# One program block for the queries and the attention of a layer, with the first attention steps among the queries' groups

**Profile.** One profiled execution on the slowest core, in us unless ns is written; L12 is line 12 of the kernel. 1 busy time (PEld: TensorE's weight loads), 2 busy tenths in 40 slices (PEclk: granted clock), 3 DMA queues, 4 the chain that ended last, 5 costly groups with the idle time before them and its releaser, 6 DMA issues. The chain is left out here.

```text
span 1724.3 us, 41500 instructions
## 1 busy us (share of the span) xinstructions
PE 1490.8 (86%) x15371; PEld 1076.2 (62%) x15371; DVE 1080.5 (63%) x3571; ACT 817.9 (47%) x1907; POOL 889.4 (52%) x920
## 2 busy tenths in 40 slices
PE   0739999999999499999994549999999999719997
PEld 0316787877877266666662217777777777507776
DVE  4727777778877255555545527777777777425663
ACT  2315666666665322222221216666666666414442
POOL 1335877777776200000002237778898888733332
PEclk9869999999999699999997769999999999859999
DMA  7645555445551222221215564565666564043440
GB/s 219 209 119 99 113 107 103 101 98 109 108 99 39 61 61 61 61 69 60 60 41 150 179 123 97 116 116 115 120 122 122 118 119 72 24 144 125 143 152 19
DMA packets 221673, 180.01 MB, mean 104 GB/s; under 512 B 70187, under 2 KB 215024, under 8 KB 221481
## 3 DMA queue, kind: packets, MB, share of 16 engines
q1 hardware_dynamic: 215848, 167.69, 42.2%
q0 software_dynamic: 5632, 9.78, 1.9%
HBM read 95.86 MB, written 48.49 MB: 84 GB/s over the span
## 5 line engine op out<-in xcount | busy, mean ns | idle before, releaser
L1116 ACT ACTIVATE probs_a<-bank 125x448 f32<-125x448 f32 x768 | 384.4, 540 | 17.1 <-PE bank L963 8.0
L746 POOL TENSOR_TENSOR probs_a<-probs_a,mask_keep 125x448 int32<-125x448 int32 x256 | 285.3, 1137 | 99.2 <-ACT probs_a L1116 99.0
L1288 DVE CUSTOM_DVE_ANT_0 masked_scores_a<-bank,mask_add_a 112x375 bf16<-112x375 f32 x512 | 262.4, 543 | 113.1 <-PE bank L934 108.7
L746 POOL TENSOR_TENSOR probs_a<-probs_a,keep_a 125x448 int32<-125x448 int32 x256 | 286.1, 1136 | 73.3 <-ACT probs_a L1116 71.4
L1288 DVE CUSTOM_DVE_ANT_0 masked_scores_a<-bank,mask_add 112x375 bf16<-112x375 f32 x512 | 260.5, 546 | 71.1 <-PE bank L934 67.6
L934 PE MATMUL bank<-k_stack_a,q_stack_a 96*128 96x375 f16 x1024 | 292.1, 326 | 8.6 <-DMA k_stack_a<-k_low_a 3.8
L963 PE MATMUL bank<-q_stack_a,k_stack_a 97*128 97x224 f16 x1536 | 252.8, 259 | 6.8 <-DMA q_stack_a<-max_t_a 5.9
L963 PEld LDWEIGHTS bank<-q_stack_a,k_stack_a 97*128 97x128 f16 x1536 | 146.2, 98 | 66.6 <-DMA q_stack_a<-max_t_a 6.7
L1641 PE MATMUL bank<-h0h_f,ffn_w 128*128 128x448 f16 x512 | 180.5, 352 | 0.0
L1641 PE MATMUL bank<-h0l_f,ffn_w 128*128 128x448 f16 x512 | 180.4, 352 | 0.0
L1480 POOL DMA_DIRECT2D x_after_ffn<-y_f x8 | 5.9, 741 | 333.1 <-DVE y_f L1527 333.1
(11 more groups left out here) (209 smaller groups left out, 3221.9 us busy)
## 6 DMA issues: line engine op xcount, KB each, us to landing
k_stack_a<-k_high_a SPq DMA_DIRECT2D x256, 96.0 KB, 4.1
ctx_in_a<-in_ctx_dram SPq DMA_DIRECT2D x64, 375.0 KB, 3.6
w_in_e<-in_L_ffn_W_dram SPq DMA_DIRECT2D x16, 1024.0 KB
k_stack_a<-k_low_a SPq DMA_DIRECT2D x128, 96.0 KB, 4.4
q_stack_a<-q_split SPq DMA_DIRECT2D x128, 84.0 KB, 3.5
x_and_bias<-xb_q SPq DMA_DIRECT2D x16, 448.0 KB, 4.3
q_split<-high_q SPq DMA_DIRECT2D x32, 224.0 KB, 3.8
x_sum_a<-x_and_bias SPq DMA_DIRECT2D x64, 112.0 KB, 6.3
```

Of the source, the lines that this page charges most:

```text
L746: pool.tensor_tensor(bits, bits, cols, ALU.mult).then_inc(masked, 1)
L1116: act.activation(probs[:, i, :], score_bank[i % 3][0:CK, 0:GT], ACT.Exp, scale=DK ** -0.5).then_inc(exped, 1)
L1288: dve.tensor_tensor_reduce(masked_scores[:, use_of[x.value, h] % 3, :], bank_of(x, h)[0:S, 0:S2], mask_add[x.four][:, 0:S2], 1.0, -LARGEST ...
```

**Starting point.**

| | us |
|---|---|
| median of 3 runs (lowest to highest) | 1729.63 (1729.31 to 1733.06) |
| profiled execution, its own time | 1725.99 |
| profiled execution, span | 1724.3 |
| busy in the span: TensorE / VectorE / GpSimd / ScalarE | 1490.8 / 1080.5 / 889.4 / 817.9 |

**Task.**

```python
# B, S, D = 32, 112, 256 tokens; context of 375 rows; 16 heads of 16
x = x + jnp.tanh(g_xattn[0]) * _L0_xattn_ref(_layernorm(x, axis=-1), ctx_1024, ctx_1024, mask_1x1xSxS2_ik1, ...)
x = x + jnp.tanh(g_ffn[0]) * _L0_ffn_ref(_layernorm(x, axis=-1), ...)
x = x + jnp.tanh(g_xattn[1]) * _L1_xattn_ref(_layernorm(x, axis=-1), ctx_1024, ctx_1024, mask_BxSxS2_if1, ...)
x = x + jnp.tanh(g_ffn[1]) * _L1_ffn_ref(_layernorm(x, axis=-1), ...)

# the attention of a layer
q = split_heads(input_q @ w_q)
k = split_heads(input_k @ w_k)
v = split_heads(input_v @ w_v)
scores = jnp.einsum('bhqd,bhkd->bhqk', q, k) / jnp.sqrt(jnp.float32(D_K))
scores = jnp.where(mask == 0, jnp.float32(NEG), scores)
attn = jax.nn.softmax(scores, axis=-1)
per_head = jnp.einsum('bhqk,bhkd->bhqd', attn, v)
concat = per_head.transpose(0, 2, 1, 3).reshape(b, -1, N_HEAD * D_K)
return concat @ w_o + b_o
```

**Change tried.** The queries' block of each layer is gone. A class `Queries` holds its work, one method for each engine, and each engine of the attention's block goes through the list `ORDER`: steps q0 to q9 of the queries with the attention's steps a0, a1 and a2 between them, and then step a3 and all later ones. The queue of loads has its own list, `LOADS`. The loop over middle pairs of groups is unrolled. The queries' products use three banks in turn (4 to 6) in place of two pairs (4 to 7), since bank 7 is the attention's. The ones are written by GpSimd in step a2 in place of a0, and the queue of loads no longer waits for them. Loads of queries wait for the store of their group, and the first row of scores waits for the last transposed group. The pads that VectorE clears now stand ahead of the first group. The feed-forward weights are freed before layer 1. The methods `gpsimd`, `vector` and `scalar` of the class do what the old block's engines did, in the same order.

```diff
@@ -122,7 +122,6 @@
             "gate": sb("gate", [P, 4], F32),
             "ffn_scale": sb("ffn_scale", [P, 1], F32),
             "sign": sb("sign", [P, 2], F32),
-            "ffn_w": [sb("ffn_w0", [P, KC, F], F16), sb("ffn_w1", [P, FC, F], F16), sb("ffn_w2", [P, FC, D], F16)],
...
         }
         m["experts_cleared"] = ctx.enter_context(nc.semaphore("experts_cleared"))
         m["nobody"] = sb("nobody", [P, CAP * E * ROW // P // 14], U32)
+        of_ffn = ctx.enter_context(ExitStack())
+        m["ffn_w"] = [of_ffn.enter_context(nc.sbuf_tensor(f"ffn_w{n}", shape, F16))
+                      for n, shape in enumerate(((P, KC, F), (P, FC, F), (P, FC, D)))]
         setup_phase(nc, m, a, expert_in)
-        queries_phase(nc, m, 0, a["x"], a["mask_1x1xSxS2_ik1"], q_split, based)
-        attention_phase(nc, m, 0, based, x1, a["ctx_1024"], (m["mask_add"], m["keep"]), q_split)
+        attention_phase(nc, m, 0, based, x1, a["ctx_1024"], (m["mask_add"], m["keep"]), q_split,
+                        (a["x"], a["mask_1x1xSxS2_ik1"]))
         ffn_phase(nc, m, a, x1, x2, a["mask_BxSxS2_if1"], add_1, keep_1)
-        queries_phase(nc, m, 1, x2, None, q_split, based)
-        attention_phase(nc, m, 1, based, out, a["ctx_1024"], (add_1, keep_1), q_split, (a["L1_ffn_Wr"], expert_in))
+        of_ffn.close()
+        attention_phase(nc, m, 1, based, out, a["ctx_1024"], (add_1, keep_1), q_split, (x2, None),
+                        (a["L1_ffn_Wr"], expert_in))
         experts_phase(nc, m, a, expert_in, out)
...
-def queries_phase(nc, m, layer, x_in, mask, q_split, based):
...
+class Queries:
+
+
+    def __init__(self, m, layer, x_in, mask, q_split, based, sb, sem):
+        self.m, self.layer, self.mask = m, layer, mask
+        self.xg = [sb(f"xg{n}", [S, G, D], F32) for n in range(2)]
+        self.xb = [sb(f"xb{n}", [S, G, D], F32) for n in range(2)]
...
+    def q_bank(self, g, j):
+
+        return self.m["bank"][4 + (KC * g + j) % 3]
...
+    def sync(self, sp, s):
+        if s < NG:
+            if s > 1:
+                sp.wait_ge(self.xn_ready, s - 1)
+                sp.wait_ge(self.xb_ready, s - 1)
+            sp.dma_start(self.xg[s % 2][:, :, :], self.x_rows[s]).then_inc(self.x_loaded[s % 2], 16)
+        w = s - 1
+        if 0 <= w < NG:
+            sp.wait_ge(self.xb_ready, w + 1)
+            sp.dma_start(self.xb_rows[w], self.xb[w % 2][:, :, :]).then_inc(self.xb_stored[w % 2], 16)
+        r = s - 3
+        if 0 <= r < NG:
+            for g, (tile, ready) in enumerate(((self.high, self.high_ready), (self.high, self.high_ready),
+                                               (self.low, self.low_ready))):
+                sp.wait_ge(ready, KC * (r + 1))
+                sp.dma_start(self.q_out[g][r], tile[r % 2][:, :, :]).then_inc(self.stored[r % 2], 16)
...
+    def tensor(self, pe, s):
+        p, q = s - 1, s - 2
+        if 0 <= q < NG:
+            pe.wait_ge(self.xt_ready, KC * (q + 1))
+            if not self.layer and q == 1:
+                pe.wait_ge(self.kept, 1)
+            for j in range(KC):
+
+                wait(pe, self.low_ready, KC * q + j - 2)
+                for c in range(KC):
+                    last = pe.matmul(self.q_bank(q, j)[:, 0:GT], self.m["wq"][self.layer][:, c, j * P:(j + 1) * P],
+                                     self.xt[q % 2][:, c, :], start=c == 0, stop=c == KC - 1)
+                last.then_inc(self.q_ready, 1)
+        if 0 <= p < NG:
+            pe.wait_ge(self.xn_ready, p + 1)
+            if p > 1:
+                pe.wait_ge(self.xt_ready, KC * (p - 1))
+            for c in range(KC):
...
-def run_quads(count, lag, body):
-
-    for s in range(count + lag):
+ORDER = (("q", 0), ("q", 1), ("a", 0), ("q", 2), ("q", 3), ("a", 1), ("q", 4), ("q", 5), ("q", 6), ("q", 7), ("q", 8),
+         ("a", 2), ("q", 9))
+LOADS = (("q", 0), ("q", 1), ("a", 0), ("q", 2), ("q", 3), ("q", 4), ("a", 1), ("q", 5), ("q", 6), ("q", 7), ("q", 8),
+         ("a", 2), ("q", 9), ("q", 10))
+
+
+def run_quads(count, lag, eng, order, queries, body):
+
+
+    for what, s in order:
+        if what == "q":
+            queries(eng, s)
+        else:
+            body(Quad(s // 4, s % 4))
+    for s in range(1 + max(s for what, s in order if what == "a"), count + lag):
         body(Quad(s // 4, s % 4))
 
 
-def attention_phase(nc, m, layer, x_in, x_out, context, masks, q_split, routing=None):
+def attention_phase(nc, m, layer, x_in, x_out, context, masks, q_split, of_queries, routing=None):
...
+        queries = Queries(m, layer, *of_queries, q_split, x_in, sb, sem)
...
+                if p.value == 0:
+                    sp.wait_ge(pads_set, 4)
+                if p.four == 0:
+                    sp.wait_ge(queries.stored[p.quad % 2], 48 * (p.quad // 2 + 1))
...
+                    if d.four == 0:
+                        sp.wait_ge(queries.xb_stored[d.quad % 2], 16 * (d.quad // 2 + 1))
...
+            if not layer:
+                queries.load_mask(sp)
             load_context(Quad(0, 0))
             if layer:
                 sp.dma_start(wr[:, :, :], router.rearrange("(c p) e -> p c e", p=P)).then_inc(wr_loaded, 16)
-            sp.wait_ge(pads_set, 4)
-            sp.wait_ge(ones_set, 4)
-            run_quads(B, LAG, body)
+            run_quads(B, LAG, sp, LOADS, queries.sync, body)
...
-                if isinstance(s.value, int) and s.value == 0:
-
-                    pool.wait_ge(ctx_low_ready, KC)
+                if s.value == 2:
+
+                    pool.wait_ge(ctx_low_ready, KC * 3)
                     for n in range(4):
                         pool.memset(k_stack[n][STACK:P, :], 1.0).then_inc(ones_set, 1)
                         pool.wait_ge(ones_set, n + 1)
...
-            run_quads(B, LAG, body)
+            run_quads(B, LAG, pool, ORDER, queries.gpsimd, body)
...
             def score_row(x, h):
+                if h == 0 and x.value == 0:
+                    pe.wait_ge(queries.xt_ready, KC * NG)
                 if h == 0:
...
                 if i == 0 and isinstance(d.value, int) and d.value == 0:
 
                     pe.wait_ge(ones_set, 6)
+                    pe.wait_ge(queries.low_ready, KC * NG)
...
-            run_quads(B, LAG, body)
+            if not layer:
+                queries.turn_mask(pe)
+            run_quads(B, LAG, pe, ORDER, queries.tensor, body)
...
-            run_quads(B, LAG, body)
+            run_quads(B, LAG, act, ORDER, queries.scalar, body)
...
+            if not layer:
+                queries.cut_mask(dve)
+            run_quads(B, LAG, dve, ORDER, queries.vector, body)
```

More of the change, by code:

```diff
@@ L269, in setup_phase @@
         sems.clear()
-def queries_phase(nc, m, layer, x_in, mask, q_split, based):
[L278 to L386, removed]
-                for b in range(G):
[L388 to L402, removed]
-            def low_parts(q):
-                wait(dve, stored[q.slot], 48 * q.pair)
-                for c in range(KC):
-                    dve.wait_ge(high_ready, KC * q.value + c + 1)
-                    dve.tensor_tensor(low[q.slot][:, c, :], q_bank[q.slot][c][:, 0:GT],
-                                      high[q.slot][:, c, :], ALU.subtract).then_inc(low_ready, 1)
-            def body(s):
-                p, q = s.back(1), s.back(2)
-                if p.exists(NG):
-                    normalise(p)
-                if q.exists(NG):
-                    low_parts(q)
-                if s.exists(NG):
-                    statistics(s)
-                if not layer and isinstance(s.value, int) and s.value == 0:
-                    keep_mask()
-            run_steps(dve, NG, 2, body)
-        @block.scalar
-        def _(act):
-            def body(s):
-                p, q = s.back(1), s.back(2)
-                if q.exists(NG):
-                    wait(act, stored[q.slot], 48 * q.pair)
-                    for c in range(KC):
-                        act.wait_ge(q_ready, KC * q.value + c + 1)
-                        act.activation(high[q.slot][:, c, :], q_bank[q.slot][c][:, 0:GT], ACT.Copy).then_inc(high_ready, 1)
-                if p.exists(NG):
-                    wait(act, q_ready, KC * (p.back(2).value + 1) if p.back(2).exists(NG) else 0)
-                    for c in range(KC):
-                        act.wait_ge(turned, KC * p.value + c + 1)
-                        act.activation(xt[p.slot][:, c, :], turn_bank[p.slot][c][:, 0:GT], ACT.Copy).then_inc(xt_ready, 1)
-                if s.exists(NG):
-                    act.wait_ge(var_ready, s.value + 1)
-                    act.activation(dev[:, :], mean_var[:, :, 1], ACT.Sqrt, bias=m["eps"][0:S, :]).then_inc(dev_ready, 1)
-            run_steps(act, NG, 2, body)
-        @block.tensor
-        def _(pe):
-            def body(s):
-                p, q = s.back(1), s.back(2)
-                if q.exists(NG):
-                    pe.wait_ge(xt_ready, KC * (q.value + 1))
```

(154 more changed lines are left out.)

**Forecast.** No engine is full; chains between engines bound the queries' stage, and a fill follows. Layer 0 saves 22.6 us, layer 1 29.2 less 2; of these 50 us, 6 go for loads, leaving 44: 1686 us, range 1670 to 1705.

**After the run.** Change in run time: -3.2%.

The kernel after takes 1673.53 us (median of 4 runs, 1671.9 to 1678.39) beside 1729.47 us before in the same comparison: a ratio of 0.9679, with a 95% interval of 0.9653 to 0.9705. It is faster by 55.9 us. The forecast was 1686 us, 44 us less, in a range of 1670 to 1705.

The account below looks back on a forecast made before the run.

Parts of the forecast that it names:

- The fill of layer 0: Layer 0, last query copy to first Exp: 49.6 us before, only step 3 remaining, estimated at 14 us.
- The price of the inserted steps: Groups of each layer: two insertions of keys at up to 6.4 us each lengthen the queries by 13 us.
- The 2 us for pads ahead of layer 1's first group: Layer 1's start: vector memsets now ahead of its first group take 2 us off the 29.2 us saved there.
- the 6 us for colliding loads: Query groups: loads meeting the queries' transfers (DMA busy 0.69) take an estimated 6 us off the 50 us saved.
- The fill of layer 1: Layer 1, last query copy to first Exp: 56.2 us before, only step 3 remaining, estimated at 14 us.
- The way to the other side: Groups: three inserted steps cost 13 us each, 39 lost per layer against 36 and 40 saved; about 1732 us; slower 0.03.

**Why the direction and the range were right and the sum too small.**

**Main cause.** Between the last query copy and the first Exp of a layer stood a fill of 49.6 us in layer 0 and 56.2 us in layer 1, in which TensorE waited 11.7 us for a block's end and the first context and 11.2 us behind GpSimd's ones (layer 0; the queue of loads waited 16.0 us for the same ones). The change takes the fill down to 13.9 and 21.6 us and pays 7.8 and 6.7 us in the groups: 28.0 us less in each layer, against 55.9 us in all by the medians. No single part gives it. With the two blocks merged alone, the attention steps behind the groups and the ones left in attention step 0, the kernel took 1700.38 us (ratio 0.9848); with the ones moved as well 1692.68 us (0.9811); with the steps also put among the groups 1673.53 us (0.9679). The ones moved alone, in two blocks, gave 1707.59 us (0.9891). With one block, the steps among the groups and the ones left in step 0 it took 1678.99 us, so the steps' new place is worth 21.4 us even there (from 1700.38).

**The fill of layer 0: right.** The forecast kept one attention step, put at 14 us from a later step period of 13, between the last query copy and the first Exp. The trace has 13.9 us. The causes that it named (the block's end, the context's latency, the ones, the first steps) are those that the runs show.

**The price of the inserted steps: too high, a term that was mis-sized.** The forecast charged 13 us in each layer for two insertions of keys, from half-keys (the keys of one element are made in two halves) 3.2 us apart in the old fill, and let the groups hide none of it, though TensorE was busy for only 39.19 of 65 us there. That row was read where TensorE ran at half its clock (granted 0.50 from 106 to 129 us, the 1.2 GHz level); it says nothing of what keys cost among the groups. There the clock is granted in full for most of the time in layer 0 (0.95 over its groups, 1.00 from 94 to 100 us in the kernel after), the half-keys are 2.3 us apart (61.91 and 64.18, 96.83 and 99.12), and the matmuls take 322 ns against 521 ns where the keys stand behind the groups. The Trainium skill (TensorE: Matmul & The Clock Gate, section "What's actually happening") says that the engine's default is the throttled 1.2 GHz and that activity releases it to 2.4 GHz; the trace agrees, with 0.50 in a stretch in which the keys follow waits of 11.7 and 11.2 us, and 1.00 where the groups' matmuls run just before them. Four half-keys at 2.3 us make 9.2 us. In layer 1 the first pair is still 3.2 us apart (917.22 and 920.42, granted clock 0.67 from 917 to 925 us) and the second 2.3 us, 11.0 us for the four. So the clock accounts for about 4 us of the miss in layer 0 and 2 us in layer 1. The groups got longer by 10.0 us in layer 0 and 4.0 in layer 1 against the kernel with one block, the ones moved and the steps behind the groups (65.0 to 75.0, 66.0 to 70.0), and by 7.8 and 6.7 against the kernel before; such differences are good to about 3 us, since groups with the same code took 67.2 and 64.2 us in two kernels. That idle time of the groups took up the rest, in layer 1 above all, is argued from these differences, not shown by a run of its own.

**The 2 us for pads ahead of layer 1's first group, and the 6 us for colliding loads.** The pads that VectorE clears cost nothing there. It was done with them when it still sat idle for 2.27 us, until the first x had landed:

```profile
893.42 1.40 DVE L382 BATCH_NORM_STATS2 stats_q_a<-xg_a 112x6 f32<-112x256 f32 x4 [2.27 <-DMA xg_a<-x_after_ffn]
```

The way from the first issue to the first square root of layer 1 is still 1.7 us longer, 8.3 us after (886.94 to 895.27) and 6.6 before (915.12 to 921.70). That is the loads: x is issued 1.0 us behind the first context, and its first use comes 5.5 us after its issue (887.92 to 893.42) in place of 4.6. So the 2 us were about right in size for a wrong reason. A further cost of the loads cannot be told apart: the DMA share over layer 0's groups rose from 0.67 to 0.78, and all that these groups gained in length is 7.8 us, the inserted steps included. Insertions, pads and loads together were put at 34 us for both layers and measured 14.4: 19.6 us too much.

**The fill of layer 1: too low.** It was put at 14 us as well and measured 21.6. TensorE's longest waits there, in the kernel after (957 to 979 us):

```profile
PE bank L943 <- DMA q_stack_a<-max_t_a: 7.2, 1, 7.2
PE bank L922 <- DVE max_parts_a L1279: 2.9, 1, 2.9
```

The first row says that the scores of step 4 waited 7.2 us for the row maxima to land, which in layer 0 took 0.2 us. Layer 1 also loads two masks for each element, and DMA is 0.89 busy in this stretch; but it is as busy in layer 0's fill, so this share does not tell the two apart. That the masks are what holds the maxima was not tried. The same wait stood in the kernel before, over 978 to 1035 us:

```profile
PE bank L872 <- POOL ctx_low_a L811: 22.7, 2, 11.5
PE bank L963 <- DMA q_stack_a<-max_t_a: 5.1, 1, 5.1
```

The step that failed was to give layer 1 the remainder of layer 0: the wait for GpSimd (the first row) is gone after the change, but nothing in it takes the wait for the maxima away, and that one measured between 1.4 and 5.7 us in the four kernels that hold only parts of the change. This miss of 7.6 us goes against the other: 44 + 19.6 - 7.6 is the 56.0 us by which the two stretches became shorter. That the sum was only 12 us short is thus partly luck, as one error covered part of the other.

**The way to the other side.** The forecast named as the strongest way to no gain that each of three inserted steps costs the groups a full period of 13 us. That did not come about: attention step 0 and the two with keys cost 7.8 us together in layer 0.

**What to carry to other kernels.**

Price work that is to be moved by the clock and the waits of the place that it goes to, not of the place that it leaves: rows of an idle fill held durations at half the clock, and the same matmuls took 322 ns in place of 521 ns among the groups. Where a change acts at two places, read the remaining waits at each: layer 1 kept a wait for DMA that layer 0 did not have. A fill at the border of two stages may hold several waits one behind the other; list them by stretch before giving one of them a name, since taking one away (18 us here for the ones moved alone, 25.6 us for the two blocks merged alone) does not add up with taking away the other (33.3 us for both). One-time work on an engine with slack, as GpSimd's 12.3 us of ones, is cheapest where nobody waits for that engine's next result, and among the groups most of it was hidden even in a worse place (5.5 to 8.6 us lost of the 24.6 that it takes in both layers).

**What the runs showed of the hardware.**

A granted clock that falls from 1.00 to 0.50 does not double the matmul records: 128x375 in f16 went from 322 ns (the kernel after, 56 to 68 us) to 521 ns (the kernel before, 106 to 129 us), a factor of 1.6. The DMA moved 207 GB/s over layer 0's groups after, against 198 before, with a busy share of 0.78 against 0.67. GpSimd wrote ones into 32 x 3072 f16 elements in 2.7 us (10.78 us for four), as long in the fill as among the groups (10.89 us).
